# The last table's rows by products with 0/1 matrices, in a recommender's embedding step

## The diff under test

The last table (number 25) is no longer gathered. It is loaded whole into SBUF, as 50 cuts of 125 rows (row p * 50 + c lies in partition p of cut c). Its indices are spread over all partitions once, clamped and wrapped. For each step and each cut, VectorE compares the 256 indices of the step with the one row number that each partition holds, which gives a 125 x 256 matrix of zeros and ones, and TensorE multiplies the cut by it; 50 products summed in PSUM are the table's rows, already turned, and ScalarE copies them to their place. The matrices are made five at a time (a set) into a ring of two sets, and part of a step's products is run in the step before. The single-row loads of SyncE now serve table 23 for the second tile, so GpSimd has 49 gathers a step. Some one-input operations of the preparation are written with a second, broadcast input.

```diff
-    BY_ROW = TABLES - 1
+    PICKED = TABLES - 1
+    BY_ROW = PICKED - 2
+    CUT = 125
+    CUTS = VOCAB // CUT
+    SET = 5
+    SETS = CUTS // SET
+    RING = 2
+    AHEAD = 5
+    BESIDE = 3
...
     def group_tables(k):
-        return range(k * GROUP, min(TABLES, (k + 1) * GROUP))
+        return range(k * GROUP, min(PICKED, (k + 1) * GROUP))
...
+            for k in range(CUT_LOADS):
+                cuts = slice(k * LOADED, (k + 1) * LOADED)
+                for a, b in ((0, EVEN), (EVEN, CUT)):
+                    sp.dma_start(hot_table[a:b, cuts, :],
+                                 tables[PICKED, :, :].rearrange("(p c) d -> p c d", c=CUTS)[a:b, cuts, :])\
+                        .then_inc(table_loaded[k], 16)
...
+            def hot_rows(i, first, last):
+                for c in range(first, last):
+                    if c % LOADED == 0:
+                        pe.wait_ge(table_loaded[c // LOADED], 32)
+                    if c % SET == 0:
+                        pe.wait_ge(hot_made, SETS * i + c // SET + 1)
+                    mm = pe.matmul(hot_ps[:, 0:SLOTS * P], hot_table[:, c, :], hot[0:CUT, c % (RING * SET), :],
+                                   start=(c == 0), stop=(c == CUTS - 1))
+                    if c % SET == SET - 1:
+                        mm.then_inc(hot_used, 1)
...
                         if s == 0:
                             mlp_block(i, k)
+                            if k < SETS - AHEAD:
+                                hot_rows(i, (AHEAD + k) * SET, (AHEAD + k + 1) * SET)
+                        else:
+                            hot_rows(i + 1, BESIDE * (k + 1), min(BESIDE * (k + 2), AHEAD * SET - 2))
...
+                        if s == 0 and k == SETS - AHEAD:
+                            act.wait_ge(hot_used, SETS * (i + 1))
+                            for z in range(SLOTS):
+                                act.activation(vecT[z][:, :, 1 + PICKED], hot_ps[:, z * P:(z + 1) * P], ACT.Copy)\
+                                    .then_inc(hot_copied, 1)
...
+            def hot_set(i, q):
+                if type(i) is not int or q >= RING:
+                    dve.wait_ge(hot_used, SETS * i + q - RING + 1)
+                for k in range(SET):
+                    made = dve.tensor_scalar(hot[0:CUT, (q % RING) * SET + k, :],
+                                             hot_row[0:CUT, bass.ds(i, 1), :, :].rearrange("q i s p -> q (i s p)"),
+                                             cut_row[0:CUT, q * SET + k:q * SET + k + 1], None, ALU.is_equal)
+                made.then_inc(hot_made, 1)
+
+            for q in range(AHEAD + RING):
+                hot_set(0, q)
...
+                        if s == 0 and k <= 2:
+                            hot_set(i, AHEAD + RING + k)
+                        if s == 0 and 3 <= k <= 4:
+                            hot_set(i + 1, k - 3)
+                        if s == 1 and k in (0, 2, 3):
+                            hot_set(i + 1, {0: 2, 2: 3, 3: 4}[k])
+                        if s == 1 and k == 5:
+                            hot_set(i + 1, AHEAD)
...
+                hot_set(i + 1, AHEAD + 1)
```

More of the change, by code:

```diff
@@ L51, in recommender_kernel @@
     ROW_BYTES = 4 * D
-    PIECES = [(0, 2), (2, 13), (13, TABLES)]
+    PICKED = TABLES - 1
+    BY_ROW = PICKED - 2
+    PIECES = [(0, 2), (2, 13), (13, PICKED)]
+    CUT = 125
[5 more added lines that the diff above has]
+    BESIDE = 3
+    assert CUT * CUTS == VOCAB and SET * SETS == CUTS and SETS % RING == 0
+    CUT_LOADS = 5
+    LOADED = CUTS // CUT_LOADS
+    EVEN = CUT // 16 * 16
     idx_columns = indices.rearrange("n (p t) -> p n t", t=TILES)
@@ L80, in recommender_kernel @@
         ident = sb("ident", [P, P])
[L81 to L87, removed]
+        raw_idx = sb("raw_idx", [P, PICKED, TILES], i32)
+        clamped = sb("clamped", [P, PICKED, TILES])
+        table_i = sb("table_i", [P, PICKED], i32)
+        table = sb("table", [P, PICKED])
+        table_plus = sb("table_plus", [P, PICKED, TILES])
+        row_idx = sb("row_idx", [P, PICKED, TILES], i32)
+        limits = sb("limits", [P, 3])
         near_clamped = sb("near_clamped", [1, STEPS, P])
@@ L90, in recommender_kernel @@
         near_start = sb("near_start", [1, STEPS, P], i32)
+        cut_i = sb("cut_i", [P, CUTS], i32)
+        cut_row = sb("cut_row", [P, CUTS])
+        hot_raw = sb("hot_raw", [P, BATCH], i32)
+        hot_row = sb("hot_row", [P, STEPS + 1, SLOTS, P])
+        hot_table = sb("hot_table", [CUT, CUTS, D])
+        hot = sb("hot", [P, RING * SET, SLOTS * P])
+        near_raw = hot[0:1, 0:BATCH // (SLOTS * P), :].rearrange("a r c -> a (r c)").bitcast(i32)
         dense_sb = sb("dense_sb", [P, TILES, FEATURES])
@@ L102, in recommender_kernel @@
         wp_pair = sb("wp_pair", [PAIRS + 1, CHUNKS, OUT])
-        rows = [sb(f"rows{s}", [P, TABLES, D]) for s in range(SLOTS)]
+        rows = [sb(f"rows{s}", [P, PICKED, D]) for s in range(SLOTS)]
         vecT = [sb(f"vecT{s}", [P, P, N]) for s in range(SLOTS)]
@@ L113, in recommender_kernel @@
         out_ps = ps("out_ps", [P, OUT])
-        mlp_ps = ps("mlp_ps", [P, 2, 512])
+        mlp_ps = ps("mlp_ps", [P, 512])
+        hot_ps = ps("hot_ps", [P, 512])
+        dense_ps = [mlp_ps, hot_ps]
         idx_loaded = [sem(f"idx_loaded{k}") for k in range(len(PIECES))]
@@ L130, in recommender_kernel @@
         idx_ready = sem("idx_ready")
+        limits_ready = sem("limits_ready")
+        cut_i_ready = sem("cut_i_ready")
+        cut_ready = sem("cut_ready")
+        hot_loaded = sem("hot_loaded")
+        table_loaded = [sem(f"table_loaded{k}") for k in range(CUT_LOADS)]
+        hot_step = sem("hot_step")
+        hot_made = sem("hot_made")
+        hot_used = sem("hot_used")
+        hot_copied = sem("hot_copied")
         near_loaded = sem("near_loaded")
@@ L180, in _ @@
                 sp.dma_start(raw_idx[:, first:last, :], idx_columns[:, first:last, :]).then_inc(idx_loaded[k], 16)
-            sp.dma_start(near_raw[:, :, :], indices[BY_ROW:BY_ROW + 1, :].rearrange("a (p t) -> a p t", t=TILES))\
-                .then_inc(near_loaded, 16)
+            sp.dma_start(near_raw, indices[BY_ROW:BY_ROW + 1, :]).then_inc(near_loaded, 16)
+            for k in range(CUT_LOADS):
[4 more added lines that the diff above has]
+                        .then_inc(table_loaded[k], 16)
             sp.dma_start(wp_mlp[:, :], wp[0:D, :]).then_inc(wp_loaded, 16)
@@ L205, in _ @@
             pool.memset(ident[:, :], 0.0).then_inc(ident_zeroed, 1)
-            pool.iota(table_i[:, :], [[1, TABLES]], base=0, channel_multiplier=0).then_inc(table_i_ready, 1)
+            pool.iota(table_i[:, :], [[1, PICKED]], base=0, channel_multiplier=0).then_inc(table_i_ready, 1)
+            pool.iota(cut_i[:, :], [[1, CUTS]], base=0, channel_multiplier=CUTS).then_inc(cut_i_ready, 1)
             pool.wait_ge(ident_zeroed, 1)
@@ L231, in _ @@
                     pe.wait_ge(denseT_copied, t // 4 - 1)
-                mm = pe.matmul(mlp_ps[0:FEATURES, (t // 4) % 2, (t % 4) * P:(t % 4 + 1) * P],
+                mm = pe.matmul(dense_ps[(t // 4) % 2][0:FEATURES, (t % 4) * P:(t % 4 + 1) * P],
                                dense_sb[:, t, :], ident[:, :], start=True, stop=True)
@@ L235, in _ @@
                     mm.then_inc(denseT_done, 1)
+            def hot_rows(i, first, last):
[8 more added lines that the diff above has]
+                        mm.then_inc(hot_used, 1)
+            pe.wait_ge(denseT_copied, TILES // 4)
+            hot_rows(0, 0, AHEAD * SET)
             pe.wait_ge(mlp_loaded, MLP_LOADS * 16)
             def mlp_block(i, c):
-                pe.wait_ge(mlp_copied, MLP_EV * i + max(c, 1))
-                dst = mlp_ps[:, c % 2, 0:SLOTS * P]
+                pe.wait_ge(mlp_copied, MLP_EV * i + c + 1)
+                dst = mlp_ps[:, (c % 2) * SLOTS * P:(c % 2 + 1) * SLOTS * P]
                 if c < K0:
@@ L245, in mlp_block @@
                 elif c < K0 + K1:
-                    pe.wait_ge(mlp_copied, MLP_EV * i + K0 + 1)
                     for k in range(K0):
@@ L250, in mlp_block @@
                 else:
-                    pe.wait_ge(mlp_copied, MLP_EV * i + K0 + K1 + 1)
                     for k in range(K1):
@@ L256, in _ @@
             with pe.Fori(0, STEPS) as i:
-                pe.wait_ge(wp_loaded, 16 * (2 + len(WP_LOADS)))
-                pe.wait_ge(ones_ready, 2)
-                pe.wait_ge(gram_zeroed, 1)
                 for s in range(SLOTS):
@@ L265, in _ @@
                             mlp_block(i, k)
-                        if k == GROUPS - 1:
-                            pe.wait_ge((copied_dve, copied_act)[(g - 1) % 2], GROUPS * i + (g - 1) // 2 + 2)
+                            if k < SETS - AHEAD:
+                                hot_rows(i, (AHEAD + k) * SET, (AHEAD + k + 1) * SET)
+                        else:
+                            hot_rows(i + 1, BESIDE * (k + 1), min(BESIDE * (k + 2), AHEAD * SET - 2))
```

(65 more changed lines are left out.)

## The computation

```python
h = relu(dense @ W0 + b0); h = relu(h @ W1 + b1); m = h @ W2 + b2   # 13 -> 512 -> 256 -> 128
emb = vmap(lambda tbl, idx: tbl[idx])(emb_tables, emb_indices)      # 26 x 2048 x 128
T = concatenate([m[:, None, :], transpose(emb, (1, 0, 2))], axis=1) # 2048 x 27 x 128
Z = einsum('bnd,bmd->bnm', T, T)
y = concatenate([m, Z[:, row, col]], axis=1) @ Wp + bp              # pairs row < col
```

## Baseline

| | |
|---|---|
| median of 3 runs (lowest to highest) | 534.22 us (533.99 to 534.35) |
| the profiled execution's own time | 536.22 us |
| its span in the profile | 534.4 us |
| GpSimd busy | 387.4 us (72%), 415 instructions |
| TensorE busy (weight loads beside it) | 336.9 us (63%); 210.7 us (39%) |
| ScalarE busy | 121.7 us (23%) |
| VectorE busy | 96.7 us (18%) |
| chain that ended last | GpSimd 72%, issue 23%, TensorE 2%, all others 3% or less |
| mean granted TensorE clock | 0.728 |

### Profiler output for the unedited kernel

How to read it: one execution, slowest core, us unless ns; L and a number is a source line. 1 busy time by engine, 2 the same in 40 slices (tenths; PEclk the granted TensorE clock), 3 DMA queues, 4 the chain that set the end, 5 groups by cost and what they waited for, 6 DMA issues and landing times.

```text
span 534.4 us, 13519 instructions
## 1 busy us (share of the span) xinstructions
PE 336.9 (63%) x4944; PEld 210.7 (39%) x4944; DVE 96.7 (18%) x105; ACT 121.7 (23%) x181; POOL 387.4 (72%) x415
## 2 busy tenths in 40 slices
PE   3096616965688627885369735697268862685536
PEld 2064313642436314462236423264144631463223
DVE  6021201221211211112012111111121121121201
ACT  2032301323123211323113221240312321132211
POOL 6777777777777777777777777777777777777730
PEclk9558758597668856588586975668766875879857
DMA  7433433434343333434333343333434333343420
GB/s 161 67 56 54 76 55 55 74 53 75 53 72 54 73 54 54 73 55 72 53 67 59 55 72 53 71 56 55 71 54 73 53 74 53 53 75 55 72 33 20
DMA packets 23049, 33.62 MB, mean 63 GB/s; under 512 B 12047, under 2 KB 13967, under 8 KB 23037
## 3 DMA queue, kind: packets, MB, share of 16 engines
q0 software_dynamic: 13056, 26.76, 33.8%
q10 hardware_dynamic: 5132, 5.08, 2.8%
q1 hardware_dynamic: 4850, 1.64, 1.4%
HBM read 29.26 MB, written 4.19 MB: 63 GB/s over the span
## 4 chain that ended last, share of the span: by engine, by line
POOL 72%; issue 23%; PE 2%; DMA 1%; DVE 1%; ACT 0%; POOLq 0%; DVEq 0%
POOL rows L218 72%; PE out_ps L296 1%; DMA rows<-in_L_rec_emb_tables_dram,row_idx 1%; PE gram_ps L284 1%; DMA raw_idx<-in_r_emb_indices_dram 0%; PE trans_ps L275 0%; POOLq L67 0%; DVE vecT L419 0%; DVE prod L428 0%; ACT pairs L364 0%; ACT vecT L354 0%; PE pair_ps L291 0%; ACT out_sb L368 0%; DVE pairT L430 0%; ACT prod L357 0%
## 5 line engine op out<-in xcount | busy, mean ns | idle before, releaser
L218 POOL DMA_INDIRECT rows<-in_L_rec_emb_tables_dram,row_idx x408 | 386.6, 948 | 126.3 <-issue 124.2
L275 PE MATMUL trans_ps<-ident,rows 128*128 128x128 f32 x416 | 88.6, 352 | 101.8 <-DMA rows<-in_L_rec_emb_tables_dram,row_idx 67.5
L275 PEld LDWEIGHTS trans_ps<-ident,rows 128*128 128x128 f32 x416 | 60.6, 178 | 143.3 <-issue 102.9
L419 DVE COPY vecT<-trans_ps 128x512 f32<-128x512 f32 (+1 forms) x56 | 61.2, 1094 | 296.4 <-PE trans_ps L275 296.4
L354 ACT ACTIVATE vecT<-trans_ps 128x512 f32<-128x512 f32 (+1 forms) x56 | 62.0, 1107 | 115.2 <-PE trans_ps L275 115.2
L296 PE MATMUL out_ps<-wp_pair,pairT 117*128 117x512 f32 (+1 forms) x96 | 72.6, 918 | 10.4 <-DVE pairT L430 10.4
L284 PE MATMUL gram_ps<-vecT 128*27 128x27 f32 x4096 | 63.1, 209 | 23.1 <-ACT vecT L354 6.9
L284 PEld LDWEIGHTS gram_ps<-vecT 128*27 128x27 f32 x4096 | 53.7, 120 | 35.8 <-issue 25.8
L244 PE MATMUL mlp_ps<-features,w_sb 14*128 14x256 f32 x64 | 35.5, 652 | 31.0 <-DMA wp_pair<-in_L_rec_Wp_dram 16.4
L248 PE MATMUL mlp_ps<-h,w_sb 128*128 128x256 f32 x128 | 43.4, 501 | 0.0
L296 PEld LDWEIGHTS out_ps<-wp_pair,pairT 117*128 117x128 f32 (+1 forms) x96 | 25.8, 285 | 43.0 <-issue 29.0
(11 more groups left out here) (28 smaller groups left out, 67.5 us busy)
## 6 DMA issues: line engine op xcount, KB each, us to landing
rows<-in_L_rec_emb_tables_dram SPq DMA_DIRECT2D x1024, 0.5 KB
rows<-in_L_rec_emb_tables_dram,row_idx POOLq DMA_INDIRECT x408, 3.4
out_dram<-out_sb ACTq DMA_DIRECT2D x16, 256.0 KB, 2.9
w_sb<-in_L_rec_W_dram ACTq DMA_DIRECT2D x1, 512.0 KB
wp_pair<-in_L_rec_Wp_dram SPq DMA_DIRECT2D x14, 26.0 KB
wp_mlp<-in_L_rec_Wp_dram SPq DMA_DIRECT2D x1, 256.0 KB
w_sb<-in_L_rec_W_dram ACTq DMA_DIRECT2D x1, 128.0 KB
wp_pair<-in_L_rec_Wp_dram SPq DMA_DIRECT2D x6, 18.0 KB
```

Of the source, the lines that this page charges most:

```text
L218: pool.indirect_dma_start(out=rows[s][:, n, :], out_offset=None, in_=table_rows, in_offset=bass.IndirectOffsetOnAxis(ap=row_idx[:, n, t:t ...
L275: mm = pe.transpose(trans_ps[g % 2][:, n % GROUP, :], rows[s][:, n, :], ident[:, :])
L419: dve.tensor_copy(vecT[s][:, :, 1 + GROUP * k:1 + GROUP * k + m].rearrange("d b n -> d n b"), trans_ps[0][:, 0:m, :]).then_inc(copied_dve, 1)
```

## A guess before measuring

The prediction took GpSimd's sequence of gathers to bound the kernel: 534.2 us, less 20.0 for removed gathers, plus 60 for compares holding gathers up, gives 574 us, 8 in 10 between 540 and 610.

## On the chip

New time over old: 0.9916, so faster.

The changed kernel takes 531.0 us (median of 20 runs, 526.38 to 534.69) against 534.34 us of the kernel before (20 runs beside it). The ratio is 0.9916, with a 95% interval of 0.9901 to 0.9931: faster by 0.8% (the two medians by themselves give 0.9938), where 16 gathers fewer were worth 20.0 us or 3.7%.

What follows compares the result with a forecast made beforehand.

Steps and rivals of the forecast that it cites:

- The removed term: On GpSimd's path: 16 gathers of the last table gone at 1.25 us each, 20.0 us saved.
- The failed step: VectorE's added compares delaying GpSimd's gathers: likeliest 0.7 us for each of 87 sets of five, 60 us (45 to 95).
- the reading on which it stood: On GpSimd: a gather cannot finish during a one-source SBUF-to-SBUF VectorE operation, nor in the 30 ns between two.
- the 0.2 us assumed: On VectorE: the time of one compare of 256 elements, making a set of five 1.0 to 1.3 us.
- TensorE's term: 50 added products a step: 34 us at the old clock, 77 us with existing work, about 55 us at full clock.
- close to bounding, not beyond: TensorE would stay busy, be granted more clock and nearly bound the kernel, at about 55 us a step.
- inside 61.5: TensorE's work a step, about 55 us at full clock, would fit within 61.5 us.
- The forecast for the other side: GpSimd writes between compares, losing under 0.1 us a set; TensorE's clock rises enough; about 520 us. Faster had chance 0.11.

## Review

### Why the prediction was wrong

The main cause of the measured outcome: the change took 20.0 us of gathers away, the compares that it added cost the gathers under 1 us, and two other things kept most of the 20 us from showing. TensorE's chain, with 50 products a step in it, took 61.2 us a step, as much as GpSimd's remaining gathers, started late, and ended with 25 products for a ninth step that does not exist; with only a fifth of the products the kernel took 522.5 us instead of 531.0. And VectorE's long two-source operations at the start held three gathers for 8.8 us; with this preparation on ScalarE and a fifth of the products it took 513.7 us, and the last gather ended 19.2 us sooner than in the kernel before.

- The removed term, 16 gathers x 1.25 us = 20.0 us, was right: with both obstacles away the last gather ended 19.2 us sooner (the three held gathers are the 8.8 us of difference between the two kernels with a fifth of the products).
- The failed step: the price of the compares, 0.7 us for each of 87 sets of five, 60 us in all, and the reading on which it stood, "a gather cannot finish while a one-source SBUF-to-SBUF operation runs, nor in the 30 ns between two of them". In the changed kernel the gathers behind the first 45 us took 0.94 or 0.95 us with eight exceptions of 0.99 to 1.06: below 1 us in all, not 60, although a compare was longer than the 0.2 us assumed (0.37 in the mean). The reading fitted the two long gathers of the kernel before by coincidence. They ended about 0.12 us behind a one-source operation, but what fits all the long gathers is the operation that ran at their start. For the second one that was a two-source operation, whose row the prediction left out; in the timeline of the kernel before it is

```profile
10.33 1.21 DVE L405 SCALAR_TENSOR_TENSOR near_wrapped<-near_clamped,near_wrapped 1x1024 f32<-1x1024 f32 x1
```

  It ended at 11.54, and the gather that had started at 10.73 ended at 12.39, 0.85 us later, with the one-source operation of 11.58 to 12.26 running beside it for nearly all of that. The first long gather, which started at 8.70 and took 1.72 us, likewise ended 0.83 us behind an operation of 8.69 to 9.59, which has one source (int32 in), and ran beside the one-source f32 operation of 9.62 to 10.30. So a one-source operation at its start seems to hold a gather too; one that runs beside its last 0.8 us did not. The three long gathers of the changed kernel fit: they ended 0.71, 0.79 and 0.77 us behind the end of a two-source operation. With the compares written as two-source operations, 75 gathers in the loop lengthened by a tenth or two of a microsecond each, and GpSimd ended 11.6 us later.
- The Trainium skill, page "SBUF — State Buffer", section "Who interferes with whom", states that a VectorE instruction with two SBUF inputs contends with a GpSimd instruction that reads SBUF; the gathers of 4.67, 3.41 and 3.54 us, gone when ScalarE did that work, agree. The same page's section "SBUF: two separate sides" warns that f32 copies in VectorE's two-port mode keep GpSimd from writing descriptors; the last 0.83 us of the gather that started at 8.70, beside an f32 operation that took 0.68 us for 1024 elements where a two-source one took 1.21, do not show such a hold.
- The preparation's two-source operations were part of the change, and the prediction passed over them. The trace of the kernel before priced them: a two-source operation beside a gather cost 0.7 us there, and the new ones are 3.5 to 3.8 us long.
- TensorE's term was right in its busy time (55 us forecast at full clock; 56.0 of 64 us measured, about 53.5 a step of 61.2) and in the clock rising with the work (0.71 to 0.97). It was wrong in the verdict, "close to bounding, not beyond": TensorE set the end. What the sum left out is the idle time that a step cannot fill, some 7.7 us, of which 5.7 are waits for ScalarE and VectorE within a tile. Busy and idle together are 61.2 us, and "inside 61.5" had no room for a late start or for the clock: at 1.00 one step took 58.7 us, at 0.95 the next took 62.7.
- The forecast for the other side, GpSimd losing under 0.1 us a set and 520 us at the end, named the right size for the compares; the 11 us that it lacks are the two obstacles above.

TensorE's chain starts late because its first product waits until 28.11 us for compares that wait for the preparation. With the preparation on ScalarE it started at 22.85, but then waited 4.89 us for the single-row loads of table 23, which SyncE issues behind its other loads; that kernel took 529.9 us, not to be told from 531.0. How much the kernel would gain without the 25 products for a ninth step, or with those loads sooner, was not tried.

### What to carry to other kernels

When the bottleneck engine is relieved, price the chain of the engine that takes the work over, busy time and unavoidable waits together, against the new step; of two engines at one pace, the one that starts late sets the end. Look at the last pass of a loop for work done ahead that nobody will use. Fixing one of two such limits alone may show nothing: moving the preparation alone gave nothing measurable, and 8.8 us once TensorE's products were cut. Before a slow instruction is blamed on its neighbour, list every operation that overlaps it, from its start on, and ask which one's end fits in all instances.

### What the runs showed of the hardware

- A gather issued by GpSimd waits near its start for a two-source VectorE operation between SBUF places: 4.67, 3.41 and 3.54 us instead of 0.94 beside operations of 3.5 to 3.8 us. An operation with a single source seems to have held one as well: the gather of the kernel before that started together with an int32-to-f32 operation of 0.90 us took 1.72. Exactly where in the gather the held step lies is not settled: two gathers of the changed kernel (12.32 and 13.60 us) that began just before such an operation ended were not held, and the one of 14.85 us met an operation that began 0.42 us behind its start, with a cast and a fill running without a gap before it.
- Short compares held it less: 75 gathers above 1 us in the loop with two-source compares of 418 ns, 11.6 us over the kernel; 5 with one-source compares of 374 ns, under 1 us. Whether these one-source compares run two elements at a time no run here shows.
- The granted clock followed the work: 0.728 before, 0.961 with 850 product instructions more, 0.774 with a fifth of them. An instruction of 256 columns of the dense network took 0.339 us before (43.4 us for 128) and 0.237 in the changed kernel (30.3 us for 128); a new product instruction took about 0.24 (ten in 2.36 us in the chain).
